# Gate rows of half 1 ahead of the loop, and new instruction orders, in a fused cross-attention block

## The edit

- The product of half 1's x rows with W_gate, and the bias, are computed ahead of the loop, in place of six filler matmuls (products of constants whose result nothing reads), and copied to SBUF by ACT. In the loop the context's product stands alone in the bank and one DVE instruction adds the two.
- The sum "variance + shift" that the reciprocal square root takes is done on DVE instead of POOL, for both layer norms; POOL keeps the power.
- POOL's low part of the values, of the context, and the masks stand behind the sums of half 0; `rms`, `values_hi(1)` and the gates' tanh move to later places in ACT's list.
- The copy of the combined gate weights moves from DVE to ACT, and their matmul stands earlier on PE; `hat(0)` stands ahead of half 1's maxima on DVE; scores of half 1's third part stand ahead of `rows1(0)` on PE.
- The lists of all three engines for the loop are in a new order.

The helper functions and the beginnings of the lists (the remaining hunks only reorder calls in the loop):

```diff
--- before.py
+++ after.py
@@ -107,6 +107,7 @@
         ya = sb("ya", [128, HALVES, D])
         x1 = sb("x1", [128, HALVES, D])
         x2 = sb("x2", [128, HALVES, D])
+        zx = x2[:, 1, :]
         yd = sb("yd", [128, HALVES, D])
...
@@ -305,6 +309,8 @@
             def values_lo(h):
                 b = slice(J * h, J * h + J)
                 pool.wait_ge(a_cn, h + 1)
+                if h == 0:
+                    pool.wait_ge(v_v3, 1)
                 g.tensor_tensor(cn_lo[0:KP, b, :, :], last_values(h),
                                 cn_hi[0:KP, b, :, :].bitcast(fp32), ALU.subtract).then_inc(p_cn, 1)
 
...
@@ -314,25 +320,22 @@
                                 ALU.mult).then_inc(p_mask, 1)
 
             def stats(h):
-
-                w, u, r2, v, rstd = [small[:, h, k:k + 1] for k in range(5)]
+                w, v = small[:, h, 0:1], small[:, h, 3:4]
                 pool.wait_ge(a_ssq, h + 1)
                 g.tensor_scalar(w, ssq[:, h:h + 1], EPS1 / D, EPS1 * EPS0, ALU.mult, ALU.add).then_inc(p_w, 1)
-                pool.wait_ge(p_w, 4 * h + 1)
-                pool.wait_ge(v_bn, h + 1)
-                g.tensor_tensor(u, w, mv[:, h, 1:2], ALU.add).then_inc(p_w, 1)
-                pool.wait_ge(p_w, 4 * h + 2)
-                g.tensor_tensor(r2, u, neg_half[:, :], ALU.pow).then_inc(p_r2, 1)
-                g.tensor_scalar(v, ssq[:, h:h + 1], 1.0 / D, EPS0, ALU.mult, ALU.add).then_inc(p_w, 2)
-                pool.wait_ge(p_w, 4 * h + 4)
-                g.tensor_tensor(rstd, v, neg_half[:, :], ALU.pow).then_inc(p_rstd, 1)
+                g.tensor_scalar(v, ssq[:, h:h + 1], 1.0 / D, EPS0, ALU.mult, ALU.add).then_inc(p_v, 1)
+
+            def row_scale(h):
+                pool.wait_ge(v_u, h + 1)
+                g.tensor_tensor(small[:, h, 2:3], small[:, h, 1:2], neg_half[:, :], ALU.pow).then_inc(p_r2, 1)
+
+            def norm_scale(h):
+                pool.wait_ge(p_v, h + 1)
+                g.tensor_tensor(small[:, h, 4:5], small[:, h, 3:4], neg_half[:, :], ALU.pow).then_inc(p_rstd, 1)
 
             def stats2(h):
-                u, r3 = [small[:, h, k:k + 1] for k in (5, 6)]
-                pool.wait_ge(v_bn2, h + 1)
...
@@ -427,9 +437,17 @@
                 act.wait_ge(rows_in_s, 16)
                 nc.scalar.activation(gates[:, :], gates_in, ACT.Tanh).then_inc(a_gate, 1)
 
+            def gate_rows_in():
+                act.wait_ge(pe_zx, 1)
+                nc.scalar.activation(zx, ps[:, 7, 0:D], ACT.Copy).then_inc(a_zx, 1)
+
             def gate(h):
-                act.wait_ge(pe_z, h + 1)
-                nc.scalar.activation(ya[:, h, :], ps[:, 7, 0:D], ACT.Tanh, scale=0.5).then_inc(a_t, 1)
+                if h:
+                    act.wait_ge(v_zs, 1)
+                else:
+                    act.wait_ge(pe_z, 1)
+                nc.scalar.activation(ya[:, h, :], ya[:, 1, :] if h else ps[:, 7, 0:D], ACT.Tanh,
+                                     scale=0.5).then_inc(a_t, 1)
 
             def squares(h):
                 act.wait_ge(v_fused, h + 1)
...
@@ -628,8 +652,8 @@
                 values_in(1, 1)
                 rows2_in(0)
                 hidden_in(0, 0)
+                rows2_in(1)
                 hidden_in(0, 1)
-                rows2_in(1)
                 hidden_in(1, 0)
                 hidden_in(1, 1)
 
@@ -637,20 +661,20 @@
             context_in(0, 0)
             exp0(0, 0)
             context_hi(0)
+            context_in(1, 0)
             exp0(0, 1)
-            context_in(1, 0)
             exp0(0, 2)
+            gate_weights_in()
+            weights0()
+            gate(0)
             values_hi(0)
-            weights0()
-            gates_tanh()
-            gate(0)
             squares(0)
+            rows_in(0)
             context_hi(1)
-            rows_in(0)
-            rms(0)
+            gate_rows_in()
             exp0(1, 0)
+            queries_in(0, 0)
             exp0(1, 1)
-            queries_in(0, 0)
             exp0(1, 2)
             queries_in(0, 1)
             queries_hi(0, 0, 0)
@@ -658,7 +682,6 @@
             queries_hi(0, 1, 0)
             queries_hi(0, 1, 1)
             probs0_in(1, 1)
-            values_hi(1)
             general = is_general(nc.scalar)
             with act.If(general == 0):
                 fast()
...
@@ -750,6 +773,11 @@
                 dve.wait_ge(pe_c0T, h + 1)
                 v.tensor_copy(c0T[:, h, :], ps[:, 6, 384:512]).then_inc(v_c0T, 1)
 
+            def gate_sum():
+                dve.wait_ge(pe_z, 2)
+                dve.wait_ge(a_zx, 1)
+                v.tensor_tensor(ya[:, 1, :], ps[:, 7, 0:D], zx, ALU.add).then_inc(v_zs, 1)
+
             def gated(h):
                 dve.wait_ge(a_t, h + 1)
                 dve.wait_ge(pe_m, h + 1)
@@ -775,6 +803,11 @@
                 v.bn_stats(bst[:, k, :], src[:, h, :]).then_inc(mid, 1)
                 dve.wait_ge(mid, h + 1)
                 v.bn_aggr(mv[:, k, :], bst[:, k, :]).then_inc(done, 1)
+
+            def variance(h):
+                dve.wait_ge(v_bn, h + 1)
+                dve.wait_ge(p_w, h + 1)
+                v.tensor_scalar(small[:, h, 1:2], mv[:, h, 1:2], small[:, h, 0:1], None, ALU.add).then_inc(v_u, 1)
 
             def hat(h):
                 dve.wait_ge(v_bn, h + 1)
...
@@ -833,6 +866,8 @@
                                        in1=x1[:, h, :], op0=ALU.mult, op1=ALU.add).then_inc(v_x2, 1)
                 dve.wait_ge(v_x2, h + 1)
                 moments(x2, h, 1, v_bns2, v_bn2)
+                dve.wait_ge(v_bn2, h + 1)
+                v.tensor_scalar(small[:, h, 5:6], mv[:, HALVES + h, 1:2], EPS1, None, ALU.add).then_inc(v_u2, 1)
 
             def hat2(h):
                 dve.wait_ge(v_bn2, h + 1)
...
@@ -897,129 +934,131 @@
 
             def fast():
                 masked(0)
+                masked(1)
                 queries_lo(0, 1, 1)
                 probs0_in(1, 2)
-                masked(1)
+                reciprocal(0)
                 masked(2)
-                reciprocal(0)
                 normalise(0)
                 reciprocal(1)
                 masked(3)
                 normalise(1)
-                contexts0_in()
                 reciprocal(2)
                 normalise(2)
+                masked(4)
+                reciprocal(3)
                 probs_lo(0)
-                reciprocal(3)
+                probs_lo(1)
+                normalise(3)
+                reciprocal(4)
+                contexts0_in()
+                masked(5)
+                normalise(4)
                 contexts0_T_in(1)
-                probs_lo(1)
+                masked(6)
+                reciprocal(5)
                 probs_lo(2)
-                normalise(3)
+                normalise(5)
+                gate_sum()
+                reciprocal(6)
+                probs_lo(3)
+                normalise(6)
                 gated(1)
-                masked(4)
+                probs_lo(4)
                 fused(1)
-                probs_lo(3)
+                masked(7)
+                probs_lo(5)
                 scaled(1)
-                masked(5)
+                probs_lo(6)
                 spread(1)
-                masked(6)
-                masked(7)
...
@@ -1035,10 +1074,10 @@
             queries0_in()
             any_attended()
             maxima0(0, 0)
+            context_in(0, 1)
+            context_in(1, 1)
             find_general()
-            context_in(0, 1)
             maxima0(0, 1)
-            context_in(1, 1)
             probs0_in(0, 0)
             general_in()
             maxima0(0, 2)
@@ -1048,17 +1087,17 @@
             sums0(0)
             contexts0_join(0)
             contexts0_join(1)
-            gate_weights_in()
             contexts0_join(2)
             contexts0_T_in(0)
             gated(0)
             fused(0)
             scaled(0)
             spread(0)
+            variance(0)
+            hat(0)
+            maxima0(1, 0)
+            rows_in(0)
             maxima0(1, 1)
-            maxima0(1, 0)
-            hat(0)
-            rows_in(0)
             maxima0(1, 2)
             maximum0(1)
             sums0(1)
@@ -1158,17 +1197,18 @@
 
             def gate_rows(h):
                 pe.wait_ge(pack3_in, 16)
+                pe.wait_ge(v_wz, 1)
                 if h:
-                    pe.wait_ge(v_q, 4)
-                else:
-                    pe.wait_ge(v_wz, 1)
+                    pe.wait_ge(a_t, 1)
                 for t in range(DT):
                     mm(ps[:, 7, 0:D], xT[:, t, h * 128:(h + 1) * 128], wgx[:, t, :], start=(t == 0), stop=False)
 
             def gate_bias(h):
                 pe.wait_ge(bias_in, 16)
                 pe.wait_ge(p_const, 2)
-                mm(ps[:, 7, 0:D], ones[0:1, :], bgate[0:1, :], start=False, stop=False)
+                ins = mm(ps[:, 7, 0:D], ones[0:1, :], bgate[0:1, :], start=False, stop=(h == 1))
+                if h:
+                    ins.then_inc(pe_zx, 1)
 
             def contexts0_T(h):
```

(178 more changed lines are left out.)

126 lines of the change are left out of this document (53 added, 73 removed).

## The computation

```python
# layer 0, x: (32, 56, 256), ctx: (32, 1500, 128)
memory_proj = ctx @ W_mem.T
attn = softmax(x @ memory_proj.T / sqrt(256))
memory_context = attn @ memory_proj
gate = sigmoid(concat([x, memory_context]) @ W_gate.T + b_gate)
x = rmsnorm(x + gate * memory_context) * norm_w
# layer 1, 16 heads of 64
q = (layernorm(x) @ Wq) * 64 ** -0.5
k, v = split(ctx @ Wkv)
attn = softmax(where(mask, q @ k.T, finfo.min))
x = x + tanh(attn_gate) * ((attn @ v) @ Wo)
x = x + tanh(ff_gate) * (gelu(layernorm(x) @ W1) @ W2)
```

## The kernel as it stood

| what | value |
|---|---|
| time, median of 3 | 118.52 us (118.29 to 118.88) |
| the profiled execution's own time | 118.27 us |
| its span on the slowest core | 116.5 us (cores: 115.5 to 116.5) |
| PE busy | 109.5 us (94% of the span) |
| PEld busy | 95.1 us (82%) |
| DVE busy | 70.4 us (60%) |
| ACT busy | 61.0 us (52%) |
| POOL busy | 19.4 us (17%) |
| chain that ended last | PE 83%, DVE 6%, DMA 6%, issue 2% |
| granted TensorE clock | 9 (90% or more) in all 40 slices |

### One profiled run, no edit

One profiled execution on the slowest core, in us unless ns is written; L12 is line 12 of the kernel. 1 busy time (PEld: TensorE's weight loads), 2 busy tenths in 40 slices (PEclk: granted clock), 3 DMA queues, 4 the chain that ended last, 5 costly groups with the idle time before them and its releaser, 6 DMA issues.

```text
span 116.5 us, 2373 instructions; the slowest of 8 cores (115.5 to 116.5 us)
## 1 busy us (share of the span) xinstructions
PE 109.5 (94%) x836; PEld 95.1 (82%) x836; DVE 70.4 (60%) x210; ACT 61.0 (52%) x152; POOL 19.4 (17%) x32
## 2 busy tenths in 40 slices
PE   6869997998999999899999999999999999999990
PEld 6754685654998788789999999899999988999970
DVE  0066768186049788999799879789993531320101
ACT  5004750142877464787778687979854255231200
POOL 3000623029995200320000000000000020110000
PEclk9999999999999999999999999999999999999999
DMA  3899999999880028000090000000000000000011
GB/s 106 206 282 286 299 310 343 320 348 338 255 329 17 0 39 324 3 0 0 17 329 20 0 0 3 0 6 0 0 0 3 6 0 0 0 3 6 3 53 48
DMA packets 3338, 12.52 MB, mean 107 GB/s; under 512 B 373, under 2 KB 762, under 8 KB 2938
## 3 DMA queue, kind: packets, MB, share of 16 engines
q1 hardware_dynamic: 3322, 12.32, 33.2%
HBM read 12.06 MB, written 0.26 MB: 106 GB/s over the span
## 4 chain that ended last, share of the span: by engine, by line
PE 83%; DVE 6%; DMA 6%; issue 2%; SPq 1%; DVEq 0%
PE ps L1240 8%; PE ps L1199 6%; PE ps L1279 6%; PE ps L1295 6%; PE ps L1304 6%; DMA ctxT<-in_ctxt 6%; PE ps L1227 5%; PE ps L1255 4%; PE ps L1256 4%; PE ps L1257 4%; PE ps L1229 4%; PE ps L1228 4%; PE ps L1213 4%; PE ps L1153 4%; PE ps L1125 4%; PE ps L1271 3%
## 5 line engine op out<-in xcount | busy, mean ns | idle before, releaser
L472 ACT ACTIVATE ctxT<-ctxT,cmin 128x375 f32<-128x375 f32 x28 | 16.9, 605 | 3.8 <-DVE cmin L808 3.6
L808 DVE CUSTOM_DVE_ANT_0 ctxT<-ps,mbias 128x375 f32<-128x375 f32 x28 | 14.9, 547 | 3.8 <-issue 2.3
L825 DVE TENSOR_TENSOR pT_lo<-ps,pT_hi 125x384 fp32r<-125x384 f32 x28 | 14.7, 551 | 2.6 <-ACT pT_hi L481 2.2
L481 ACT ACTIVATE pT_hi<-ps 125x384 fp32r<-125x384 f32 x28 | 13.0, 491 | 5.5 <-PE ps L1240 5.3
L1240 PE MATMUL ps<-ident,ctxT 128*125 128x128 f32 x84 | 13.0, 276 | 0.0
L1240 PEld LDWEIGHTS ps<-ident,ctxT 128*125 128x125 f32 x84 | 11.8, 187 | 0.6 <-issue 0.2
L819 DVE TENSOR_SCALAR ctxT<-ctxT,rsum 128x375 f32<-128x375 f32 x28 | 11.6, 414 | 0.7
L1255 PE MATMUL ps<-pT_hi,cn_hi 125*128 125x256 f32 (+1 forms) x36 | 11.7, 324 | 0.0
L1227 PE MATMUL ps<-cT_hi,q_hi 128*128 128x376 f32 x28 | 10.7, 383 | 0.4 <-DVE cmin L808 0.3
L1257 PE MATMUL ps<-pT_hi,cn_lo 125*128 125x256 f32 (+1 forms) x36 | 10.8, 300 | 0.0
L1256 PE MATMUL ps<-pT_lo,cn_hi 125*128 125x256 f32 (+1 forms) x36 | 10.8, 300 | 0.0
(11 more groups left out here) (123 smaller groups left out, 207.7 us busy)
## 6 DMA issues: line engine op xcount, KB each, us to landing
ctxT<-in_ctxt SPq DMA_DIRECT2D x6, 500.0 KB, 10.1
ctx<-in_ctx SPq DMA_DIRECT2D x2, 768.0 KB, 19.3
wq<-in_wq SPq DMA_DIRECT2D x2, 512.0 KB, 14.8
ctxT<-in_w SPq DMA_DIRECT2D x1, 1024.0 KB, 6.9
wo<-in_wo SPq DMA_DIRECT2D x1, 1024.0 KB, 6.0
wq<-in_w SPq DMA_DIRECT2D x1, 1024.0 KB, 5.8
ctx<-in_nat SPq DMA_DIRECT2D x1, 512.0 KB, 10.5
wkT<-in_wkt SPq DMA_DIRECT2D x1, 512.0 KB, 16.3
```

The costliest lines, as they stand in the source:

```text
L472: nc.scalar.activation(v, v, ACT.Exp, bias=cmin[:, n:n + 1], scale=-1.0, accum_out=sums[:, n:n + 1]).then_inc(a_exp, 1)
L808: v.tensor_tensor_reduce(out=sc[:, n % RING, :], in0=ps[:, SB[n % 2], ODD:ODD + CH], in1=mbias[:, b, :], scale=-1.0, scalar=-NEG, op0=ALU. ...
L825: v.tensor_tensor(pT_lo[0:KP, u % 2, :, cols], transposed(n), pT_hi[0:KP, u % 2, :, cols].bitcast(fp32), ALU.subtract).then_inc(v_pT, 1)
```

## A guess before measuring

The prediction took PE to bound the kernel, where DVE can keep up. Its four terms, 0.5, 0.4, 1.3 and 0.2 us, sum to 2.4 us: 118.5 - 2.4 = 116.1 us, between 114.8 and 118.0.

## Timing with the edit

The kernel now needs 2.7% less time.

The changed kernel takes 115.43 us (median of 4, 114.95 to 116.05); the kernel before, run beside it, 118.67 us. The ratio is 0.9733 with a 95% interval of 0.9676 to 0.979: faster, by 3.24 us where 2.4 us were forecast.

The account below looks back on a forecast made before the run.

Parts of the forecast that it names:

- PE bounds the kernel: Whole kernel: 83% of the chain that ended last is PE, so taking work or waits off PE's list shortens the span.
- Term 1: Ahead of the loop: gate weights copied on ACT instead of DVE remove PE's 0.7 us wait; counted as 0.5 us.
- Term 2: Before half 0's queries: `hat(0)` ahead of the maxima and third scores in the waiting time start the queries earlier; 0.4 us.
- Terms 3 and 4: Loop: gate rows and bias leave it, 1.3 us; new order of the engines' lists there, 0.2 us won.
- The tail: Behind the loop: dense PE work in both orders, so nothing to win there.
- The feared way to the other side: Loop: nearly full DVE sets the new order's pace, gains become waits, order costs 1 us more: 119.5 us; slower had chance 0.07.

## Afterwards

### Why the prediction was right, and where a step missed

The forecast said 116.1 us, and 115.43 us were measured, inside its range; the kernel became faster by 3.24 us, not 2.4. That the sum came out near is in part luck, as its terms did not: one was three times too small and had the wrong cause, one twice too large, and two that were booked apart turned out to be worth something only together.

- *PE bounds the kernel, and what leaves PE's list shortens it where DVE keeps up: right as stated, and the condition mattered.* With the gate rows and bias taken out of the loop alone, in the old order, the stretch from the first tile to the end fell from 78.37 to 77.93 us, for 1.49 us of PE's list removed. The chain then ran over ACT and DVE for 7 us, and PE waited for them where it had multiplied before.
- *Term 1, the wait for the gate weights, 0.5 us to be won by copying them on ACT instead of DVE: mis-sized, and its mechanism was wrong.* The stage from the first scores to the end of the second product of half 0's context became 1.61 us shorter (14.89 to 13.28). The rows showed PE waiting 0.7 us for a copy on DVE, and the forecast asked only what that copy cost, not why DVE was so late. DVE was late because a sum of 3 elements took 1.27 us: it waited for a subtraction of 768 columns on POOL, which read SBUF at the same time. With that one subtraction moved behind the sums in the old kernel, the instruction fell to 0.15 us, PE's wait for the copy was gone though the copy was still DVE's, and the stage fell to 14.17 us, 0.72 less; with the subtraction, and the copy on ACT that it needs, put back ahead in the changed kernel, the stage grew by 0.57 us. The other 0.9 to 1.0 us come with the rest of the new order in front of the loop: without the subtraction in the way PE has no gap in this stage in either order, and the same matmuls stand closer together in the new one. Which exchange of neighbours does it was not tried. The copy on ACT and its matmul early are no gain on their own: added to the kernel before, with POOL's subtraction left where it was, they made PE wait 1.6 us for the joined contexts on all cores, its granted clock fell to 0.50 on five of eight, and the kernel became 3.5 us slower.
- *Term 2, `hat(0)` ahead of the maxima on DVE and the third scores ahead of the transposes on PE, 0.4 us: too large.* The stage from the gate's products to the queries fell from 5.12 to 4.94 us, 0.18 us. With the new orders but six fillers in the gate rows' place it is 5.42 us, longer than before, so this term hangs on what stands in that place too.
- *Terms 3 and 4, 1.3 us for the gate rows out of the loop and 0.2 us for the order: near in sum (1.87 us measured against 1.5), wrong in its division.* From the first tile to the end, the move alone, made in the kernel before, is worth 0.44 us, the new order alone, with the gate rows and bias put back into the loop, 0.14 us, and 1.29 us (1.87 - 0.44 - 0.14) appear only with both. The forecast priced removed PE work in full and the order as an extra. The old order could not pay the full price: of the 1.49 us that gate rows and bias held in PE's list, 1.09 came back, as transposes (0.48 and 0.25 us) and scores (0.36 us) that waited for DVE and ACT. In the new order they were worth 1.73 us, as nearly all of the time was won. That the new order can use it because PE scores tiles 4 to 7 ahead of the gate's last product is read off the lists and not tested by itself.
- *The tail: right.* From the last values' matmuls to the end both kernels take 20.36 us (93.52 to 113.88 before, 90.22 to 110.58 after).
- *Missed altogether: POOL's new order.* The masks stand ahead of the context keys' low part and wait for their DMA (until 28.32 us on the slowest core, a wait of 4.4 us), and on that core PE's first tile waited 1.0 us for POOL; the stage there is 8.31 us instead of 7.03. With the low part first it is 7.03 us on all cores. The gains of the stages add up to 3.7 us, of which 3.24 reached the time; whether this wait is the difference stays open, as the time with the low part first (115.32 us) does not separate from 115.43.

The main causes of the measured 3.24 us are thus two: 1.61 us in front of the loop, of which 0.6 to 0.7 us is DVE no longer waiting for POOL's subtraction (shown by moving it away and back) and the rest PE's new order (read from the starts of its matmuls, not run alone), and 1.87 us from the first tile to the end, from moving the gate rows and bias out of it together with an order that lets PE use the time.

The feared way to the other side, DVE setting the pace of the new order, did not come: DVE is busy 10.73 of 11.40 us in a stretch of the loop, and the loop is shorter.

### What to carry to other kernels

When an instruction of a few elements takes a microsecond, look at what the other engines do in that very stretch: here its end fell within 0.03 us of the end of POOL's subtraction on all eight cores, and moving that subtraction alone showed that the microsecond was a wait and not a cost. A wait that the profile puts down to one engine's copy can be another engine's further up: ask why the releaser was late before pricing its removal. Price work taken off the bounding engine only in an order that can use the time; move and order were worth 0.44 and 0.14 us apart and 1.87 us together. And compare stages core by core: whole executions of one kernel scattered by 1 us and more, and the first data reached the cores up to 1 us apart, while the stretch from the first tile to the end agreed within about 0.1 us on all eight cores.

### What the runs showed of the hardware

- DVE's weighted sum, an instruction with two SBUF inputs, waited for POOL's subtraction, with two SBUF inputs as well, to its end: 1.27, 0.75 and 1.60 us for the same 3 elements, each ending within 0.03 us of the subtraction's end, and 0.15 us without it. The Trainium skill, "SBUF — State Buffer", section "SBUF: two separate sides", calls the port pair of the two engines "an exclusive lock, not a bandwidth split"; these runs agree for this pair.
- The new order has met the same wait once in the loop. POOL's low part of half 1's values and a scaling on DVE (SBUF to SBUF, one input) in the changed kernel, core 0:

```profile
69.56 1.86 POOL L314 TENSOR_TENSOR cn_lo<-ctx,cn_hi 125x768 fp32r<-125x768 f32 x1 [19.05 <-ACT cn_hi L405]
```

```profile
69.97 1.66 DVE L852 TENSOR_SCALAR ctxT<-ctxT,rsum 128x375 f32<-128x375 f32 x1
...
72.55 0.41 DVE L852 TENSOR_SCALAR ctxT<-ctxT,rsum 128x375 f32<-128x375 f32 x1
```

  The scaling takes 1.66 us instead of 0.41, and 1.65 to 1.67 us on all eight cores. What this costs the kernel was not tried.
- Not every pair waits. During POOL's subtraction from 35.65 to 37.50 us DVE's instructions that read PSUM kept their time (0.62 us for the low part of the queries, as elsewhere), a reciprocal of one element per partition, SBUF to SBUF, kept its 0.15 us, and a scaling during a mask (POOL, one 8-bit input, 1.50 us) took 0.56 us instead of 0.41. DVE's timeline, same core:

```profile
36.07 0.62 DVE L831 TENSOR_TENSOR q_lo<-ps,q_hi 128x448 fp32r<-128x448 f32 x1
...
37.73 0.56 DVE L852 TENSOR_SCALAR ctxT<-ctxT,rsum 128x375 f32<-128x375 f32 x1
```

- With the gate weights early and on ACT in the kernel before, PE waited 1.58 to 1.62 us once, on all eight cores. Behind it the granted clock stayed at 1.00 on three cores and fell to 0.50 on five, for 3.4 us on three and for 6.8 us on two, with PE shown as busy meanwhile. So the wait alone does not decide it. In the kernel before, with waits of 0.7 and 0.4 us in the same stretch, the clock stayed at 1.00.
